# Edges in single padded tiles, and message sums taken two tiles late from rings of four

**Profile.** The page is one execution under the profiler, slowest core; times in us unless marked ns, Lnnn a source line. Parts: engine busy times, 40 slices in busy tenths (PEclk is TensorE's granted clock), DMA queues, the critical chain, the costliest instruction groups (busy, mean ns, idle before and its releaser), DMA issues. The chain is left out here.

```text
span 2049.3 us, 33415 instructions
## 1 busy us (share of the span) xinstructions
PE 1705.4 (83%) x10211; PEld 1207.2 (59%) x10212; DVE 976.8 (48%) x1994; ACT 725.9 (35%) x1707; POOL 570.5 (28%) x661
## 2 busy tenths in 40 slices
PE   1432496789999979799899999868999999898994
PEld 1210242368888845555899999854555555564663
DVE  8100027977677637634000000076888888642233
ACT  1000123535555523345222211144555555441331
POOL 6777300010111012225000000045555455224132
PEclk6755598999999989899899999958999999999997
DMA  6000107210110050155756563075555555529985
GB/s 168 7 19 18 29 0 288 98 25 17 21 20 10 1 140 10 34 206 148 274 201 241 187 242 116 16 197 149 158 154 153 154 153 153 157 95 263 343 269 184
DMA packets 134913, 262.35 MB, mean 128 GB/s; under 512 B 35920, under 2 KB 53684, under 8 KB 130348
## 3 DMA queue, kind: packets, MB, share of 16 engines
q1 hardware_dynamic: 93708, 175.62, 26.2%
q0 software_dynamic: 41120, 85.63, 14.8%
HBM read 203.73 MB, written 57.38 MB: 127 GB/s over the span
## 5 line engine op out<-in xcount | busy, mean ns | idle before, releaser
L1990 PE MATMUL acc<-prod,ohy 128*64 128x256 f32 x1176 | 278.9, 387 | 11.5 <-issue 7.7
L2035 ACT ACTIVATE ohy<-oh,RECS 128x64 f32<-128x64 f32 x784 | 207.9, 336 | 175.3 <-PE acc L1990 166.0
L1990 PEld LDWEIGHTS acc<-prod,ohy 128*64 128x64 f32 x1176 | 154.5, 138 | 152.8 <-issue 88.6
L1967 POOL DMA_INDIRECT rows<-up_dram,idx x196 | 185.7, 947 | 180.1 <-DVE prod L2103 121.4
L415 PE MATMUL ps<-FT,Wqkv 128*128 128x512 f32 (+1 forms) x192 | 99.8, 636 | 125.0 <-issue 125.0
L1993 PE MATMUL acc<-prod,ohy 128*64 128x256 f32 x784 | 202.2, 396 | 0.0
L2103 DVE TENSOR_TENSOR prod<-w_ps,rows 128x768 f32<-128x768 f32 x196 | 185.5, 947 | 0.0
L266 POOL DMA_INDIRECT rec_dram<-recs,pos x157 | 160.1, 1020 | 57.7 <-issue 48.9
L1703 PE MATMUL hid_ps<-FT,W 128*128 128x188 f32 x1024 | 168.3, 326 | 0.7 <-ACT FT L1740 0.7
L1766 DVE TENSOR_SCALAR FT<-y_ps,b2T 128x188 f32<-128x188 f32 x32 | 13.2, 414 | 322.6 <-PE y_ps L1715 322.6
L1703 PEld LDWEIGHTS hid_ps<-FT,W 128*128 128x128 f32 x1024 | 165.9, 193 | 0.9 <-issue 0.9
(11 more groups left out here) (378 smaller groups left out, 2750.1 us busy)
## 6 DMA issues: line engine op xcount, KB each, us to landing
W<-in_L_ffn_w SPq DMA_DIRECT2D x16, 4096.0 KB, 15.8
bankW_sp<-in_L_ffn_W_sp SPq DMA_DIRECT2D x2, 4096.0 KB, 25.0
xin<-zeros SPq DMA_DIRECT2D x31, 256.0 KB
h_dram<-h3e SPq DMA_DIRECT2D x24, 256.0 KB, 3.9
h<-h_dram SPq DMA_DIRECT2D x24, 256.0 KB
QF<-q_dram SPq DMA_DIRECT2D x20, 250.0 KB, 4.1
xin_sp<-zeros SPq DMA_DIRECT2D x18, 256.0 KB
xin_fq<-zeros SPq DMA_DIRECT2D x18, 256.0 KB
```

Of the source, the lines that this page charges most:

```text
L1967: pool.indirect_dma_start(out=rows[:, t, :], out_offset=None, in_=up_dram, in_offset=bass.IndirectOffsetOnAxis(ap=idx[:, par, t:t + 1], ax ...
L1990: upper = lambda m: nc.tensor.matmul(acc[0:HALFB, bank, :].rearrange("p (b c) -> p b c", c=MUL)[:, m:4:3 - m, :], ohs[:, 1 + m, :], pr[:, ...
L2035: last = nc.scalar.activation(ohy[:, t % OHY, i, :], oh[:, par, t, :], ACT.Copy, scale=RECS[:, bass.ds(BATCH * g + t, 1), 4 + i])
```

**Starting point.**

| what | before |
|---|---|
| median of 3 runs | 2047.56 us |
| the profiled execution, its own time | 2051.53 us |
| span of its trace | 2049.3 us |
| mean granted TensorE clock | 0.904 |
| TensorE matmul busy | 1705.4 us (83%) |
| VectorE busy | 976.8 us (48%) |
| ScalarE busy | 725.9 us (35%) |
| GpSimd busy | 570.5 us (28%) |

**Computes.**

```python
x = x + graph_attention(layernorm(x), src, dst)    # 1250 nodes, 512 wide, 20000 edges; the edges sorted by dst
x = x + moe_top2(layernorm(x))                     # 8 experts, hidden 2048
x = x + edge_messages(layernorm(x), edge_attr_4, edge_attr_8, src, dst)
x = x + shared_ffn_and_two_top1_banks(layernorm(x))  # 8 experts a bank, hidden 256
...
# edge_messages: a small network on edge_attr_8, then the products, summed by receiver
h = edge_feats
for W in (W_mlp1, W_mlp2, W_mlp3):
    h = SILU_2MOM * silu(h @ W / sqrt(W.shape[0]))
w1, w2, w3, w4 = split(h @ W_mlp4 / sqrt(64), 4)
p1 = w1 * s0 * y0;              p2 = (w2 * s0)[:, :, None] * y1[:, None, :]
p3 = w3[:, :, None] * s1 * y0;  p4 = w4 * einsum('eum,em->eu', s1, y1) / sqrt(3)
msg0 = segment_sum(concatenate([p1, p4], -1), receiver)
msg1 = segment_sum(concatenate([p2, p3], 1), receiver)
```

**Change tried.** EPP goes from 2 to 1, so each block is padded to single tiles of 128 edges: GROUPS and ETILES are both 176. TT1 is no longer rounded up to an even number and is 17. `count_edges` still builds the target one-hots (`ohD`) for two tiles in one instruction, but grants, waits and counts by the tile. In `messages` VectorE adds `acc` to `MSG` after every tile, two tiles behind; `prod` and `acc` have four buffers. The two PSUM banks for this come from `send_rows`, which now uses half of `w_ps`. Node numbers for 176 groups have a tile of their own, and three index tiles are freed after the attention.

```diff
-LANES, EPP = 128, 2
+LANES, EPP = 128, 1
...
-TT1 += TT1 % 2
...
-                        every = count[:, 0:GROUPS]
+                        every = numbers[:]
... count_edges, VectorE
                         def one_hots(g, k):
-                            n = EPP * g
                             dve.wait_ge(granted, g + 1)
                             dve.sem_inc(tick, 1)
-                            dve.wait_ge(counted, n + EPP)
-                            nc.vector.tensor_tensor(ohD[:, EPP * k:EPP * (k + 1), :], ..., ALU.is_equal)
-                            for t in range(EPP):
-                                last = nc.vector.tensor_scalar(ohS[:, EPP * k + t, :], nodes16[:], halfS[:, bass.ds(n + t, 1)],
-                                                               None, ALU.is_equal)
-                            last.then_inc(hot, 1)
+                            dve.wait_ge(counted, g + 2 - k % 2)
+                            if k % 2 == 0:
+                                nc.vector.tensor_tensor(ohD[:, k:k + 2, :], ..., ALU.is_equal)
+                            nc.vector.tensor_scalar(ohS[:, k, :], nodes16[:], halfS[:, bass.ds(g, 1)],
+                                                    None, ALU.is_equal).then_inc(hot, 1)
... messages
-            OHY = 4
+            OHY, SUMS, LAG = 4, 4, 2
...
-                prod = sb("prod", [128, 2, 8, MUL])
-                acc, w_ps = pb("acc", [128, 2, 512]), pb("w_ps", [128, 4, 512])
-                load_mix, ..., mix_on_dve = send_rows(st, picks)
+                prod = sb("prod", [128, SUMS, 8, MUL])
+                blocks_of = sb("blocks_of", [128, GROUPS + LAG], I32)
+                acc, w_ps = pb("acc", [128, SUMS, 512]), pb("w_ps", [128, 4, 512])
+                load_mix, ..., mix_on_dve, mixed_out = send_rows(st, picks, w_ps[:, 2, :], w_ps[:, 3, :])
... sum_tile, TensorE
-                            bank, ohs, pr = t // EPP % 2, ohy[:, t % OHY], prod[:, t % 2]
+                            bank, ohs, pr = t % SUMS, ohy[:, t % OHY], prod[:, t % SUMS]
...
-                                if t % EPP == 0:
-
-                                    pe.wait_ge(taken, BATCH // EPP * g + t // EPP + 1)
+                                pe.wait_ge(taken, n + 1)
                                 sum_tile(t)
... take_sums, VectorE
-                            block = dve.value_load(blockI[0:1, bass.ds(g1, 1)], min_val=0, max_val=BLOCKS - 1)
-                            dve.wait_ge(summed, EPP * g1 + BATCH)
+                            block = dve.value_load(blocks_of[0:1, bass.ds(g1, 1)], min_val=0, max_val=BLOCKS - 1)
+                            dve.wait_ge(summed, g1 + BATCH - LAG + 1)
                             dve.wait_ge(taken, g1 + 1)
                             sums = MSG[:, bass.ds(block, 1), :].rearrange("p a n -> p (a n)")
                             nc.vector.tensor_tensor(sums, sums, acc[:, bank, :], ALU.add).then_inc(taken, 1)
... work, VectorE
-                                dve.wait_ge(summed, n + BATCH - 1)
+                                dve.wait_ge(summed, n + BATCH + 1 - SUMS)
...
-                                pr = prod[:, t % 2, :, :]
+                                pr = prod[:, t % SUMS, :, :]
...
-                                if t % 2 == 1:
-                                    take_sums(BATCH // EPP * g + t // 2, (t // 2 + 1) % 2)
+                                take_sums(n, (t - LAG) % SUMS)
```

More of the change, by code:

```diff
@@ L131, in gnn_moe_gnn_moe, with front @@
         tiny = sb("tiny", [128, 1])
[L132 to L139, removed]
+        blockI = sb("blockI", [128, GROUPS + 1], I32)
+        low = sb("low", [128, GROUPS])
+        def front(KT, V, turnI, quadI, endI):
             with ExitStack() as st:
@@ L178, in front @@
                 gI, start = sb("gI", [LANES, BLOCKS], I32), sb("start", [LANES, BLOCKS])
+                numbers = sb("numbers", [LANES, GROUPS])
                 odd, even = sb("odd", [LANES, GROUPS]), sb("even", [LANES, GROUPS])
@@ L238, in _ @@
                         nc.gpsimd.memset(tiny[:], EPS)
+                        nc.gpsimd.iota(numbers[:], pattern=[[1, GROUPS]], base=0, channel_multiplier=0,
+                                       allow_small_or_imprecise_dtypes=True)
                         nc.gpsimd.iota(count[:], pattern=[[1, 128]], base=0, channel_multiplier=0,
@@ L564, in query_tiles, with count_edges @@
             return QS, tiles_scored, q_split, stage, split
-        def count_edges(LA, stage, split):
+        def count_edges(LA, stage, split, turnI, quadI, endI):
             HALFN = NODES // 2
@@ L650, in one_hots @@
                         def one_hots(g, k):
-                            n = EPP * g
                             dve.wait_ge(granted, g + 1)
                             dve.sem_inc(tick, 1)
-                            dve.wait_ge(counted, n + EPP)
[L655 to L658, removed]
-                            for t in range(EPP):
-                                last = nc.vector.tensor_scalar(ohS[:, EPP * k + t, :], nodes16[:], halfS[:, bass.ds(n + t, 1)],
-                                                               None, ALU.is_equal)
-                            last.then_inc(hot, 1)
+                            dve.wait_ge(counted, g + 2 - k % 2)
+                            if k % 2 == 0:
+                                nc.vector.tensor_tensor(ohD[:, k:k + 2, :],
+                                                        nodes16[:, 0:2 * HALFB].unsqueeze(1).to_broadcast([128, 2, 2 * HALFB]),
+                                                        key16[:, bass.ds(g, 2), :].rearrange("p a t -> p (a t)")
+                                                        .unsqueeze(2).to_broadcast([128, 2, 2 * HALFB]), ALU.is_equal)
+                            nc.vector.tensor_scalar(ohS[:, k, :], nodes16[:], halfS[:, bass.ds(g, 1)],
+                                                    None, ALU.is_equal).then_inc(hot, 1)
                         groups(dve, one_hots, lambda: keys(1))
@@ L669, in _, with sums @@
                         pe.sem_inc(counted, CRING)
-                        def sums(g, k, regions):
+                        def sums(g, k, slot0, regions):
                             region = ((regions >> (2 * k)) & (REGIONS - 1)) * REGION
@@ L676, in sums @@
                             for t in range(EPP):
-                                slot = EPP * k + t
+                                slot = EPP * slot0 + t
                                 for c0, cn in PARTS:
@@ L684, in regions_of @@
                             return pe.value_load(quadI[0:1, bass.ds(quad, 1)], min_val=0, max_val=REGIONS ** 4 - 1)
[L686 to L693, removed]
+                        with pe.Fori(0, GROUPS // AHEAD) as r:
+                            for quad in range(AHEAD // 4):
+                                regions = regions_of(AHEAD // 4 * r + quad)
+                                for k in range(4):
+                                    sums(AHEAD * r + 4 * quad + k, k, 4 * quad + k, regions)
+                        for g in range(GROUPS // AHEAD * AHEAD, GROUPS):
+                            if g % 4 == 0:
+                                regions = regions_of(g // 4)
+                            sums(g, g % 4, g % AHEAD, regions)
                     @block.scalar
@@ L1771, in _, with send_rows @@
                                     nc.vector.tensor_copy(ye[b][:, c, :], turn_ps[:HALF0, c, :]).then_inc(back_moved, 1)
-        def send_rows(stack, picks):
+        def send_rows(stack, picks, turn_ps, up_ps):
             RING = 8
-            sb, pb = tile_in(stack), bank_in(stack)
+            sb = tile_in(stack)
             arrived = sems_in(stack)(*[f"expert_rows{i}" for i in range(RING)])
@@ L1789, in send_rows @@
             out_rows = sb("out_rows", [P, TILES, DIM])
-            turn_ps, up_ps = pb("turn_ps", [128, 512]), pb("up_ps", [128, 512])
             jobs = [(t, *pick) for t in range(TILES) for pick in picks]
@@ L1889, in on_dve, with all_out @@
                                                        in1=rstd[:, t:t + 1], op0=ALU.mult, op1=ALU.mult).then_inc(scaled, 1)
-            return load, first_added, store, fetch, all_stored, on_pe, on_act, on_dve
+            def all_out(engine):
+                engine.wait_ge(rows_out, TILES)
+            return load, first_added, store, fetch, all_stored, on_pe, on_act, on_dve, all_out
         def messages(MSG, picks):
@@ L1899, in messages @@
             FULL, REST = ETILES // BATCH, ETILES % BATCH
-            OHY = 4
+            SIZES = [BATCH] * FULL + [REST] * (REST > 0)
+            LOOPS = (len(SIZES) - 1) // 2
+            OHY, SUMS, LAG = 4, 4, 2
             with ExitStack() as st:
@@ L1905, in messages @@
                 (recs_loaded,) = sems_in(st)("recs_loaded")
+                (listed,) = sems_in(st)("blocks_listed")
                 arrived = sems_in(st)(*[f"rows_arrived{t}" for t in range(BATCH)])
```

(42 more changed lines are left out.)

**Forecast.** The messages, bound by TensorE, were to become bound by VectorE. Savings of 20 (messages), 8 (counting), 8 (last experts) and 5 (edge network) less 2 (front) made 39 us: 2047.6 - 39 = 2009 us, range 1990 to 2033.

**Effect.** The kernel now needs 0.62% more time.

The kernel after takes 2061.61 us (median of 8 runs, 2060.49 to 2066.49) against 2049.88 us before in the same session (8 runs). The ratio is 1.0062, 95% interval 1.0050 to 1.0073: 12 us slower, where 2009 us was forecast.

A forecast was written before the change was run, and what follows sets the result against it.

The forecast's parts named there:

- edge counting: Counting the edges, 105 us with VectorE busy for 97: 20 tiles fewer and 2 us left to waits, 8 us less.
- at about 0.52 us a tile, 20 tiles are 10 us: Counting the edges: saving of 10 us from 20 fewer tiles, of which 2 were left to waits by the tile.
- The messages: Messages stage, 380 us before: VectorE becomes the bound at 2.04 us a tile, 360 us in all, 20 less.
- the 39 us that TensorE alone would give: Messages stage: saving if TensorE alone set the pace; set aside for 20 us because VectorE would become the bound.
- the add to MSG: VectorE in the messages: the add comes once a tile instead of once in two, at 0.76 us.
- The feared stall from the add's register load: Messages: register load and two semaphore waits stall VectorE's queue by 0.35 us a tile, giving 2.4 us a tile.
- The last two banks: Last experts, 180 us for 36 tiles and the ends: two tiles less at about 4.1 us save 8 us.
- the routing with the edge network: Edge network: 2.5 batches less at about 3.2 us of TensorE, up to 8 us, of which 5 should show.
- the front: Front of the kernel: wider index steps may cost 2 us.
- The forecast slower case: VectorE's queue stalls in the messages: 422 us there, 2071 us for the whole; chance of any slower result 0.05.

**Why the prediction was wrong.**

**The main cause** is the bookkeeping that TensorE's instruction queue does once for every group of tiles. The edge counting, forecast to be 8 us shorter, became 65.3 us longer (112.2 to 177.5 us), and this alone turned a gain of about 54 us elsewhere into a loss of 12. It was priced at about 0.52 us a tile, after VectorE's busy time of 97 in 105 us, with 2 us left for waits that come by the tile. But two queues do a fixed amount of bookkeeping for every group of tiles, here called a round: TensorE's (work out the PSUM region from a register, wait for the one-hots, count up a semaphore, form two addresses) and GpSimd's (load a register, wait until the region is free, grant it to VectorE). A round of TensorE's queue took 0.69 to 0.73 us before and after. Before it carried two tiles; with the load of region numbers for every fourth round, four rounds took 3.87 us, or 0.97 us for two tiles, where VectorE needs 0.92. So from 380 to 414 us this queue was the limit even before the change, by 5%, and VectorE's busy time hid it. After, a round carried one tile, there were 176 rounds instead of 98, and the queue took 0.92 us a tile where it was undisturbed and 0.96 over the whole stage ((491.2 - 323.6) / 175).

GpSimd's grants, by the tile as well now, took 0.75 us a tile and stood behind it; up to about 370 us, where each register load took about 0.85 us instead of 0.29, they took 1.27 us and held TensorE up at times. With TensorE's bookkeeping done only once for four tiles the stage took 159.9 us, with the grants once for two 175.7 us, and with both 101.2 us. That last kernel took 1986.18 us as a whole, 0.9685 of the kernel before; it counts tiles at the end of a block in the wrong one and only shows what the bookkeeping costs. The other way round, the kernel before with TensorE's bookkeeping done twice for two tiles took 39.5 us more in the stage. The records were in the trace before the change: the idle time of TensorE's weight loads there ended in "issue", that is in nothing but their own queue, for 72.7 us.

The failed step is "at about 0.52 us a tile, 20 tiles are 10 us": it took the work of the stage to go by the tile, and TensorE's queue, which already set the pace in part of the stage before, goes by the round, of which there were 78 more.

The Trainium skill, Perfetto Trace Analysis, section "Sequencer-only Instruction (DRAIN, etc)", says that the profile shows such an instruction only while it executes, and neither its fetch and decode, nor its semaphore wait, nor the push that follows. The trace agrees: one round's register and semaphore records last 36 to 51 ns each and sum to some 0.25 us, while the round takes 0.69 us. The sum of the records doesn't show this limit, and the distance from round to round does.

**The clock was not the cause.** TensorE's granted clock fell from 0.92 to 0.51 in the stage. With fewer than half of the matmul columns left (305 of 625) the stage took 176.9 us instead of 177.5, so the matmuls were not what it waited for. In the runs the clock went with the pace: 0.67 with extra bookkeeping in the kernel before, 0.58 with TensorE's queue alone relieved in the kernel after, 0.93 once both queues were.

**The messages** were forecast to become 20 us shorter, with VectorE as the new bound at 2.04 us a tile. They became 38.8 us shorter, at 343.3 / 176 = 1.95 us a tile, TensorE's old pace: the 39 us that TensorE alone would give, which the forecast had set aside. The mis-sized term is the add to MSG, taken as 0.76 us from one place where the next instruction followed it; none of the places in the kernel before had less than 0.75. With the deeper rings, the kernel after shows 0.59 to 0.60 us, in VectorE's timeline of the messages:

```profile
1560.39 0.95 DVE L2114 TENSOR_TENSOR prod<-w_ps,rows 128x768 f32<-128x768 f32 x1
1561.26 0.68 DVE L2059 TENSOR_TENSOR MSG<-MSG,acc 128x512 f32 x1
1561.85 0.42 DVE L2113 TENSOR_TENSOR prod<-w_ps,rows 128x256 f32<-128x256 f32 x1
1562.19 0.95 DVE L2114 TENSOR_TENSOR prod<-w_ps,rows 128x768 f32<-128x768 f32 x1
1563.05 0.68 DVE L2065 TENSOR_TENSOR oh<-lane,local_dst 128x512 f32<-128x512 f32 x1
1563.65 0.68 DVE L2059 TENSOR_TENSOR MSG<-MSG,acc 128x512 f32 x1
```

0.34 + 0.87 + 0.60 and an eighth of 0.60 for the one-hots make 1.88 us. TensorE's pace in the steady part is 15.17 us for eight tiles in both kernels, 1.90 us a tile (the 1.95 has the start in it). So the bound did not pass, by a hair. The feared stall from the add's register load did not come: the adds follow each other with nothing but the products and the one-hots between them, as the rows show. How much of this the deeper rings are worth was not tried.

**The rest.** The last two banks, forecast 8 us shorter for two tiles less, became 10.8 us shorter; the routing with the edge network, forecast 5 us shorter, became 6.6 shorter; the front, forecast 2 us longer, became 1.3 longer. These three came out as forecast in direction and nearly in size. All stages but the counting were forecast to give 31 us (20 + 8 + 5 - 2) and gave 65.3 - 11.7 = 53.6 us. The forecast slower case named a stall in the messages; the loss came from another stage and another queue.

**What to carry to other kernels.**

When a group is made smaller, price the loop body of every queue by round and not by element: read the distance from round to round on each engine, and ask whether half of the work per round still covers it. An engine that is busy for 93% of a stage need not set its pace. An idle time that ends in "issue" on another engine can be such a floor; lay four or eight rounds of it beside the busy time of the full engine before making the rounds lighter. If two queues have nearly the same floor, relieving one shows almost nothing, so try them together before either is dropped as a suspect.

**What was not expected of the hardware.**

- A round of 5 to 6 register and semaphore instructions occupied TensorE's queue for 0.69 to 0.74 us, with two weight loads at a granted clock of 0.50 (376 to 480 us after) as with four at 1.00 (376 to 414 us before).
- GpSimd's queue needed 0.75 us for one register load, one wait and one increment (376 to 460 us), with none of it in its busy time (4.09 us in the stage).
- The same register load took 0.29 us there and 0.85 to 0.95 us from 325 to 370 us, where the DMA engines were full (share 0.98 to 1.04), and TensorE's register loads were longer at the same time. No run separates the two.
- A lighter stream of matmuls kept TensorE at the lower clock level for the whole stage, while the same matmuls at VectorE's pace had 0.93.
